# First attention: score and inner products over 128 rows, with stationary operands zero-padded per head

### Which function is being tuned?

```python
scores_euclid = jnp.einsum('bhtd,bhsd->bhts', q, k) / math.sqrt(D)
...
q_hyp = _expmap0(qn)
k_hyp = _expmap0(kn)
inner = -jnp.einsum('bhti,bhsi->bhts', q_hyp[..., :1], k_hyp[..., :1]) + jnp.einsum('bhtd,bhsd->bhts', q_hyp[..., 1:], k_hyp[..., 1:])
mdot = jnp.maximum(-inner, 1.0 + 1e-06)
dist = jnp.arccosh(mdot)
scores_hyper = -(dist * dist) / curv_k
scores = (1.0 - alpha) * scores_euclid + alpha * scores_hyper
scores = jnp.where(causal[None, None], scores, -jnp.inf)
attn = jax.nn.softmax(scores, axis=-1) * spike_mask
y = jnp.einsum('bhts,bhsd->bhtd', attn, v)
```

### Which lines change?

Stationary (query) operands get a tile of their own, `SST`, with a slot for each head of a pair: a head's 48 rows lie at partition 0 or 64, and all other rows of its slot hold zero. Moving (key) operands lie in `SMV`, both heads of a pair in one 128-row operand, of which the zeros select one head. The inner product's constant comes from 16 rows of 1/16 against 16 rows of the constant. Every score and inner product now contracts over all 128 rows. Staging goes by pairs of heads, with 12 transfers each, into a ring of four.

```diff
@@ -98,7 +98,8 @@
             GROUPS = B * NG
             HEADS = B * H
             PERIOD = SUB * H
-            STGS = 3
+            STGS = 4
+            LOADS = 16 * 2 * 6
             NPT = 5
             NXL = 3
             NYZ = 5
@@ -131,7 +132,8 @@
             QF = sb(ctx, "QFa", [P, 2, T])
             HI = sb(ctx, "HI", [P, 2, T], F16)
             LO = sb(ctx, "LO", [P, 2, T], F16)
-            STG = sb(ctx, "STG", [P, STGS, 4, 2, T], F16)
+            SST = sb(ctx, "SST", [P, STGS, 2, 2, T], F16)
+            SMV = sb(ctx, "SMV", [P, STGS, 2, T], F16)
             VS = sb(ctx, "VSa", [P, 2, NT, H, 32])
             XL = sb(ctx, "XL", [P, NXL, SW])
             YZ = sb(ctx, "YZ", [P, NYZ, SW])
@@ -198,25 +200,26 @@
                     pool.memset(epsc[:, :], EPS).then_inc(setup_pool, 1)
                     pool.memset(shiftc[:, :], -SHIFT).then_inc(setup_pool, 1)
                     pool.memset(VS[:, :, :, :, :].rearrange("p s i h d -> p (s i h d)"), 0.0).then_inc(setup_pool, 1)
-                    pool.wait_ge(setup_pool, 5)
+                    pool.memset(SST[:, :, :, :, :].rearrange("p g o r t -> p (g o r t)").bitcast(F32), 0.0).then_inc(setup_pool, 1)
+                    pool.memset(SMV[:, :, 0, :], 0.0).then_inc(setup_pool, 1)
+                    pool.memset(SMV[:, :, 1, :], -LOG_OFFSET).then_inc(setup_pool, 1)
+                    pool.wait_ge(setup_pool, 8)
                     for par in range(2):
-                        pool.memset(STG[64 * par + 32:64 * par + 64, :, 2, :, :], 1.0).then_inc(setup_pool, 1)
-                        pool.wait_ge(setup_pool, 6 + 2 * par)
-                        pool.memset(STG[64 * par + 32:64 * par + 64, :, 3, :, :], -LOG_OFFSET).then_inc(setup_pool, 1)
-                        pool.wait_ge(setup_pool, 7 + 2 * par)
+                        pool.memset(SST[64 * par + 32:64 * par + 64, :, 1, par, :], 1.0 / 16).then_inc(setup_pool, 1)
+                        pool.wait_ge(setup_pool, 9 + par)
                     pool.memset(VS[:, :, :, :, :].rearrange("p s i h d -> p (s i h) d")[:, :, D:D + 1], 1.0).then_inc(setup_pool, 1)
                     pool.affine_select(out=ident[:, :], in_=ident[:, :], compare_op=ALU.not_equal, fill=1.0,
                                        base=0, pattern=[[-1, P]], channel_multiplier=1).then_inc(setup_pool, 1)
 
                     pool.affine_select(out=mask[:, :], in_=mask[:, :], compare_op=ALU.is_ge, fill=MASKED,
                                        base=0, pattern=[[-1, P]], channel_multiplier=1).then_inc(setup_pool, 1)
-                    pool.wait_ge(setup_pool, 12)
+                    pool.wait_ge(setup_pool, 13)
                     pool.tensor_copy(identb[:, :], ident[:, :]).then_inc(setup_pool, 1)
                     pool.tensor_scalar(identh[:, :], ident[:, :], 1.0 / SHIFT, 0.0, ALU.mult, ALU.add).then_inc(setup_pool, 1)
 
                 @block.tensor
                 def _(pe):
-                    pe.wait_ge(setup_pool, 14)
+                    pe.wait_ge(setup_pool, 15)
                     pe.wait_ge(a_w_loaded, 64)
                     n = 0
                     for r in range(8):
@@ -324,6 +327,10 @@
                 d = n - offset
                 return d // (SUB * G) if d % (SUB * G) == 0 and 0 <= d // (SUB * G) < GROUPS else None
 
+            def at_pair(n, offset):
+                d = n - offset
+                return d // (2 * SUB) if d % (2 * SUB) == 0 and 0 <= d // (2 * SUB) < HEADS // 2 else None
+
             def at_norm(n, early, late):
                 b = at_batch(n, late)
                 if b is not None and b + 3 < B:
@@ -363,32 +370,27 @@
                         for kind, i, b in pieces(n, 3, "keh"):
                             u = units[kind, i, b]
                             if kind == "k" and i == 0 and b >= 2:
-                                for g in range(NG * (b - 2), NG * (b - 1)):
-                                    sp.wait_ge(staged[g % STGS], 320 * (g // STGS + 1))
+                                for pr in range(H // 2 * (b - 1) - STGS, H // 2 * (b - 1)):
+                                    sp.wait_ge(staged[pr % STGS], LOADS * (pr // STGS + 1))
                             sp.wait_ge(lo_ready, u + 1)
                             row = UNIT[kind] + i
                             sp.dma_start(planes_d[b % 2, 0, row], HI[:, u % 2, :]).then_inc(pl_stored[u % 2], 16)
                             sp.dma_start(planes_d[b % 2, 1, row], LO[:, u % 2, :]).then_inc(pl_stored[u % 2], 16)
-                        g = at_group(n, -16)
-                        if g is not None:
-                            b, gg = g // NG, g % NG
-                            if gg == 0:
+                        pr = at_pair(n, -12)
+                        if pr is not None:
+                            b, pp = pr // (H // 2), pr % (H // 2)
+                            if pp == 0:
                                 for i in range(2):
                                     sp.wait_ge(pl_stored[i], 32 * 2 * CH * (b + 1))
-                            if g >= STGS:
-                                sp.wait_ge(se_full, G * NT * (g - STGS + 1))
-                            rows = planes_d[b % 2].rearrange("l (o c) (q s r d) t -> l c q s r d o t", c=CH, q=2, s=2, r=2)
-                            for s in range(2):
-                                for par in range(2):
-                                    dst = 64 * par
-                                    hi, lo = rows[0, gg // 2, gg % 2, s, par], rows[1, gg // 2, gg % 2, s, par]
-                                    sp.dma_start(STG[dst:dst + D, g % STGS, :, s, :], hi).then_inc(staged[g % STGS], 16)
-                                    for qk in range(2):
-                                        first, second = (hi, lo) if qk == 0 else (lo, hi)
-                                        sp.dma_start(STG[dst + D:dst + 2 * D, g % STGS, qk:4:2, s, :],
-                                                     first[:, qk:4:2]).then_inc(staged[g % STGS], 16)
-                                        sp.dma_start(STG[dst + 2 * D:dst + 3 * D, g % STGS, qk:4:2, s, :],
-                                                     second[:, qk:4:2]).then_inc(staged[g % STGS], 16)
+                            if pr >= STGS:
+                                sp.wait_ge(se_full, 2 * NT * (pr - STGS + 1))
+                            rows = planes_d[b % 2].rearrange("l (o c) (s r d) t -> l c s r d o t", c=CH, s=NG, r=2)
+                            for par in range(2):
+                                hi, lo = rows[0, pp // NG, pp % NG, par], rows[1, pp // NG, pp % NG, par]
+                                for jj, (still, moving) in enumerate([(hi, hi), (hi, lo), (lo, hi)]):
+                                    dst = 64 * par + D * jj
+                                    sp.dma_start(SST[dst:dst + D, pr % STGS, :, par, :], still[:, 0:4:2]).then_inc(staged[pr % STGS], 16)
+                                    sp.dma_start(SMV[dst:dst + D, pr % STGS, :, :], moving[:, 1:4:2]).then_inc(staged[pr % STGS], 16)
 
                 @block.gpsimd
                 def _(pool):
@@ -514,9 +516,9 @@
                 @block.tensor
                 def _(pe):
                     def op(h, o, lo, hi):
-                        j = h % G
-                        depth = R3 + 1 if o >= 2 else R3
-                        return STG[64 * (j % 2):64 * (j % 2) + depth, (h // G) % STGS, o, j // 2, lo:hi]
+                        if o % 2 == 0:
+                            return SST[:, (h // 2) % STGS, o // 2, h % 2, lo:hi]
+                        return SMV[:, (h // 2) % STGS, o // 2, lo:hi]
 
                     def value_rows(i, b, r):
                         for k in range(CH):
@@ -564,8 +566,8 @@
                             mm.then_inc(se_full, 1)
                         if t < 3 and 0 <= s < HEADS:
                             rc = 3 * s + t
-                            if t == 0 and s % G == 0:
-                                pe.wait_ge(staged[(s // G) % STGS], 320 * (s // G // STGS + 1))
+                            if t == 0 and s % 2 == 0:
+                                pe.wait_ge(staged[(s // 2) % STGS], LOADS * (s // 2 // STGS + 1))
                             if rc >= 2:
                                 pe.wait_ge(ln_ready, rc - 1)
                             at = 0
```

### What did one profiled run look like?

How to read it: one execution, slowest core, us unless ns; L and a number is a source line. 1 busy time by engine, 2 the same in 40 slices (tenths; PEclk the granted TensorE clock), 3 DMA queues, 4 the chain that set the end, 5 groups by cost and what they waited for, 6 DMA issues and landing times. The chain is left out here.

```text
span 2506.3 us, 39194 instructions
## 1 busy us (share of the span) xinstructions
PE 2144.7 (86%) x12525; PEld 1129.4 (45%) x12526; DVE 1616.9 (65%) x3495; ACT 1493.8 (60%) x2762; POOL 595.6 (24%) x636
## 2 busy tenths in 40 slices
PE   4799998999998999996788988888886399999990
PEld 2344454444454544443222232222223288888880
DVE  4477777877777887774566656566661655555556
ACT  1387888878797978993256565565664143333332
POOL 4330404131323232112111112111012123333320
PEclk9678898979798989897789887777777599999995
DMA  1220212111111211101402232452532811111116
GB/s 43 62 70 21 64 39 59 43 55 47 51 51 40 56 37 54 41 12 43 59 25 37 43 60 92 111 144 87 142 119 76 349 38 48 44 47 45 46 38 210
DMA packets 140068, 172.38 MB, mean 69 GB/s; under 512 B 23873, under 2 KB 120338, under 8 KB 137874
## 3 DMA queue, kind: packets, MB, share of 16 engines
q1 hardware_dynamic: 131426, 149.58, 21.3%
q0 software_dynamic: 7488, 20.46, 2.7%
q10 hardware_dynamic: 1008, 0.54, 0.1%
HBM read 105.47 MB, written 65.01 MB: 68 GB/s over the span
## 5 line engine op out<-in xcount | busy, mean ns | idle before, releaser
L1273 DVE TENSOR_REDUCE NM<-sP 128x1 f32<-128x512 f32 x512 | 332.4, 684 | 231.0 <-PE sP L1152 229.2
L1083 ACT ACTIVATE PT<-tP 128x512 f32<-128x512 f32 x512 | 285.8, 603 | 262.8 <-PE tP L1164 261.2
L703 DVE CUSTOM_DVE_ANT_0 YZ<-SeP,YZ 128x512 f32<-128x512 f32 (+3 forms) x512 | 243.8, 487 | 189.8 <-PE SeP L563 166.9
L477 ACT ACTIVATE YZ<-YZ,gsc 128x512 f32<-128x512 f32 (+3 forms) x512 | 327.1, 667 | 57.8 <-DVE YZ L692 57.6
L1519 ACT ACTIVATE H<-hP,B1T 128x256 f32<-128x256 f32 x312 | 126.9, 472 | 271.5 <-PE hP L1598 206.9
L455 ACT ACTIVATE XL<-mP 128x512 f32<-128x512 f32 (+1 forms) x384 | 206.3, 537 | 68.9 <-PE mP L573 67.4
L588 PE MATMUL tPa<-ident,YZ 128*128 128x128 f32 x1280 | 245.4, 310 | 1.2 <-ACT PTa L463 0.8
L463 ACT ACTIVATE PTa<-tPa 128x512 f32<-128x512 f32 (+1 forms) x384 | 208.8, 544 | 41.0 <-PE tPa L594 36.0
L1152 PE MATMUL sP<-STGb 48*128 48x512 f16 x512 | 171.4, 448 | 42.7 <-DVE NM L1273 35.7
L692 DVE SCALAR_TENSOR_TENSOR YZ<-YZ,XL 128x1280 f32<-128x1280 f32 x128 | 195.7, 1529 | 18.6 <-ACT YZ L469 17.7
L562 PE MATMUL SeP<-STG 48*128 48x512 f16 (+3 forms) x512 | 168.9, 330 | 45.1 <-DVE mn L703 44.4
(11 more groups left out here) (303 smaller groups left out, 4153.0 us busy)
## 6 DMA issues: line engine op xcount, KB each, us to landing
STG<-planes_a_scratch SPq DMA_DIRECT2D x512, 32.0 KB, 1.9
X<-in_L_ffn_W SPq DMA_DIRECT2D x32, 512.0 KB, 4.2
weight_planes<-X SPq DMA_DIRECT2D x64, 256.0 KB, 2.3
STGb<-planes_scratch SPq DMA_DIRECT2D x96, 128.0 KB, 7.0
planes_a_scratch<-HI SPq DMA_DIRECT2D x64, 128.0 KB, 1.7
planes_a_scratch<-LO SPq DMA_DIRECT2D x64, 128.0 KB, 1.8
STG<-planes_a_scratch SPq DMA_DIRECT2D x128, 64.0 KB, 2.1
Y<-results_scratch SPq DMA_DIRECT2D x16, 512.0 KB, 8.8
```

Of the source, the lines that this page charges most:

```text
L477: act.activation(w, w, ACT.Square, bias=gsc[:, b % 2, 1, i, hh:hh + 1], scale=gsc[:, b % 2, 0, i, hh:hh + 1]).then_inc(hyp_ready, 1)
L703: dve.tensor_tensor_reduce(out=w, in0=SeP[tc % 2][:, 0:W[i]], in1=w, scale=1.0, scalar=3e38, op0=ALU.add, op1=ALU.min, accum_out=mn[:, h % ...
L1083: act.activation(PT[:, p % 4, par, kt, :], tP[x % 3][:, :], ACT.Exp).then_inc(exp_done, 1)
L1273: dve.tensor_reduce(NM[:, g % 2, col:col + 1], sP[n % 2][:, :], AX.X, ALU.max, negate=True).then_inc(max_done, 1)
```

### How fast was the old version?

| what | value |
|---|---|
| median of 3 runs | 2522.12 us (2506.71 to 2525.76) |
| profiled execution: time, span | 2506.71 us, 2506.3 us |
| TensorE matmul (PE) busy | 2144.7 us, 86% |
| VectorE (DVE), ScalarE (ACT) busy | 1616.9 us (65%), 1493.8 us (60%) |
| GpSimd (POOL) busy | 595.6 us, 24% |

### What was expected?

It took TensorE in the first attention, at a granted clock of 0.88 to 0.94, as the bound. Full clock would save 98 us; half, 48 us, off 2,522 gave 2,474 us, range 2,430 to 2,527.

### Did it help?

Run time went down by 4.2%.

| what | before | after |
|---|---|---|
| median (lowest to highest) | 2514.6 us (2506.71 to 2525.76), 4 runs | 2407.89 us (2400.53 to 2413.2), 4 runs |
| ratio | | 0.9583, 95% interval 0.9539 to 0.9626 |
| profiled execution: time, span | 2506.71 us, 2506.3 us | 2403.65 us, 2401.9 us |
| TensorE busy | 2144.7 us | 1935.2 us |
| VectorE, ScalarE busy | 1616.9, 1493.8 us | 1613.3, 1474.7 us |

A forecast was written before the change was run, and what follows sets the result against it.

The forecast's parts named there:

- The change removes nothing that is timed directly: First attention's score and inner products: zero padding costs no array time, 512-wide taking 410 ns from 48 rows, 415 from 128.
- The clock: First attention, TensorE: full rows keep or bring back 2.4 GHz for part of the lost time, worth 48 us.
- The limit from the other engines: First attention at full clock: ScalarE would be at 92% and TensorE's waits for VectorE remain, so half of 98 us.
- The ring and the transfers: First attention's staging: 24 transfers instead of 20 for four heads, same bytes, off the path; no product waits for staging.
- the slower side: First attention: clock ignores rows, smaller ring costs some 4 us in each of eight batches, 2,554 us; over 1% slower 0.07.

### Why was the prediction wrong?

The prediction forecast faster, 2,474 us with a range of 2,430 to 2,527; measured were 2,407.89 us. The side was right, the size less than half of what came, and the mechanism another one.

**The main cause.** Before, the score and inner products of 48 or 49 rows stood among products of 128 rows, and at each change of size the next weight load did not run beside the product ahead: it started only together with its own product, and the step from the one product to the next was 0.10 us longer. A 512-wide score product was followed by its mask product after 0.31 us; with 128 rows, after 0.21. Few rows as such cost next to nothing: where two inner products of 49 rows stand together (384 and 128 columns), the transposes behind them start 0.32 us after the first, and 0.21 with 128 rows, about 0.10 for the two of them and the one change. There were 14 such changes a head, four at each of the first three steps and two at the last: 14 x 128 heads x 0.10 us = 179 us of TensorE, an estimate from the steps at full clock. The busy time of TensorE fell by 209.5 us; the other 30 are of the size of the clock's share below. With only the rows put to 128 on the old staging, so that each product added up two heads, the kernel took 2,416.82 us (one run); with the new staging and 64 rows it took 2,494.28. With 64 rows in the mask product alone, or in the score product alone, eight changes a head came back and both kernels took 2,433 us. The Trainium skill, "TensorEngine Tiling (Array Packing)", section Tiling Modes, says that changing the tiling mode, not just the tile, drains TensorE. The traces have a loss that fits this, 0.10 us for each change in either direction; that a product of 64 rows or fewer counts as a mode of its own is not shown here by itself.

**The step that failed** is "The change removes nothing that is timed directly", drawn from a 512-wide product taking 410 ns from 48 rows and 415 from 128. Both durations are right, and they are beside the point: the records of products overlap (a score product of 0.39 us is followed after 0.31), and what a product costs is the distance from its start to the next start. The change removed 0.10 us at 14 of these distances a head, a term that the prediction put at nothing. The evidence was in the trace of before, in that distance and in the waits. There, from 200 to 1,000 us (engine, tile and line, what it waited for: us in total, times, longest), the weight loads of the score and the mask products sat idle for "issue", which is time in which the engine waited for nothing that the profile shows:

```profile
PEld SeP L562 <- issue: 105.7, 281, 1.2
PEld SeP L563 <- issue: 46.2, 208, 0.4
PE SeP L562 <- DVE mn L703: 29.8, 23, 4.2
```

The same waits after, in the same window; the third row of each is TensorE's wait for VectorE's combine ahead of the score product:

```profile
PEld SeP L564 <- issue: 31.9, 62, 1.3
PEld SeP L565 <- issue: 11.0, 36, 0.3
PE SeP L564 <- DVE mn L705: 75.4, 57, 2.9
```

The "issue" rows tell where late loads stand, and not what they cost: with the score product alone at 64 rows they are 105.6 and 46.7 again, in a kernel that is about 80 us faster than the one before.

**The clock** was taken as the whole of the gain, 48 us by taking half of what a full clock would give. It did rise in this window, from 0.90 to 0.93, that is from about 20% to 14% of 800 us at 1.2 GHz, 160 and 112 us; if TensorE were the only limit that would be worth 24 us at most. But the kernel with 64 rows in the mask product alone had 0.97 there and was 25 us slower than the changed one. With all these products at 64 rows it had 0.90, with the score product alone 0.94. Neither the rows nor the times go by the clock. What share of the 107 us it holds was not separated.

**The limit from the other engines** was seen rightly, as a reason to take half. TensorE's busy time fell by some 209 us, and 107 came out. Between 200 and 1,000 us TensorE stood idle for 143 us where it was 51, and nearly all of both is waits for VectorE and ScalarE; those for VectorE's combine ahead of the score product went from 29.8 to 75.4 us. VectorE and ScalarE are busy 86% and 90% of that time where they were 79% and 82%, and TensorE 82% for 94%. When eight changes of size a head are put back, they cost 25 us, and the other six 61 more. The likely reason, not taken apart from the clock, is that the first fall into TensorE's new idle time: of the 143 us, 100 are left with the score product at 64 rows and 47 with all 14 changes back. The first and the last combine of this attention stand 1,021 us apart before and 922 after: 99 of the 104 us between the two profiled spans lie in this stage.

**The ring and the transfers** cost nothing that shows, as forecast; the slower side (a wait of 4 us in each batch for staging) did not come.

### What carries over to other kernels?

Cost a product by the distance from its start to the next start, not by its own duration, and read the weight loads' rows beside it: here a load that started only together with its own product, and not beside the product ahead, marked a step that was 0.10 us too long. Where short contractions alternate with full ones, pad the short ones with zeros up to the full array: here taking away 14 changes of size a head, of 0.10 us each, gave most of the 4.2% by which the kernel got faster. After such a gain look for the engine that now holds the work back: here about half of the 209.5 us came back as TensorE's idle time, which went into waits for VectorE and ScalarE.

### What did the runs show of the hardware that was not expected?

A change from 64 to 128 rows costs as much as one from 128 to 64: out of a mask product of 64 rows into the next product took 0.16 us where 0.06 is usual between products of 128 rows, and into it 0.31 where 0.21 is usual. A product of 48 rows at one half of the array pays the same as one of 64: from a 512-wide score product to its mask product 0.31 us before, 0.32 with 64 rows. And a kernel can be slower at a higher granted clock: 2,433 us at 0.97 between 200 and 1,000 us with the mask product at 64 rows, 2,408 at 0.93 with all products at 128.
